# Attention in two passes: tiles for the maxima 22 ahead of the weight tiles, and maxima turned by VectorE in blocks of 32 tokens

### Which function is being tuned?

```python
q = (x @ w_q).reshape(B, S, N_HEAD, HEAD_DIM).transpose(0, 2, 1, 3)
k = (x @ w_k).reshape(B, S, N_KV_HEAD, HEAD_DIM).transpose(0, 2, 1, 3)
v = (x @ w_v).reshape(B, S, N_KV_HEAD, HEAD_DIM).transpose(0, 2, 1, 3)
q, k = _apply_rope(q), _apply_rope(k)
k, v = jnp.repeat(k, N_GROUP, axis=1), jnp.repeat(v, N_GROUP, axis=1)
scores = jnp.einsum('bhqd,bhkd->bhqk', q, k) * scale
attn = jax.nn.softmax(scores, axis=-1)
out = jnp.einsum('bhqk,bhkd->bhqd', attn, v)
out = out.transpose(0, 2, 1, 3).reshape(B, S, D_MODEL)
return out @ w_o
```

### What does the change do?

The first pass now runs a fixed 22 tiles ahead of the second: 22 tiles stand ahead of the loop, and each slot of a half (two to a `kt`) fills tile `slot + 22`. The last tile of the following half is thus filled and taken at slot 9. VectorE turns the negated maxima itself, with a transpose in blocks of 32 by 32, so TensorE's transpose and ScalarE's copy are gone. Its result holds four blocks of 32 tokens at different partitions, and SyncE sends each with a DMA of its own: 16 DMAs for a half in place of four. In the last unit, widening and projecting stand in the last half alone.

```diff
-    MIN = 16 * 2 * PARTS
+    BLOCKS = P // 32
+    MIN = 16 * 2 * 2 * BLOCKS
+    LEAD = 22
+    LAST = 2 * TILES - LEAD - 1
-        minus_m = k.sb("minus_m", [2 * G * HT, P], ctx=ctx)
+        turned = k.sb("turned", [P, 2 * G * HT], ctx=ctx)
...
+        def ahead(i, n, half, slot):
+            tile = half * TILES + slot + LEAD
+            n += tile // (2 * TILES)
+            if exists(i, n):
+                return i, n, tile // TILES % 2, tile % TILES
...
             def put_maxima(i, n, half):
-                sp.wait_ge(s["m_copied"], nth(unit(i, n) * 2 + half + 1))
+                sp.wait_ge(s["m_turned"], nth(unit(i, n) * 2 + half + 1))
                 for side in range(2):
                     for part in range(2):
                         row, first = side * SIDE + SPLIT + part, (part * 2 + side) * PAIRS * HT
-                        sp.dma_start(q2[n % 2][row:row + 1, half, :, :].bitcast(F32), minus_m[first:first + PAIRS * HT, :])\
-                          .then_inc(m_in[half], 16)
+                        shifts = q2[n % 2][row:row + 1, half, :, :].bitcast(F32)\
+                            .rearrange("a g (t b c) -> a b (g t) c", b=BLOCKS, c=32)
+                        for b in range(BLOCKS):
+                            sp.dma_start(shifts[:, b, :, :], turned[b * 32 + first:b * 32 + first + PAIRS * HT, :])\
+                              .then_inc(m_in[half], 16)
...
-            def turn_maxima(i, n, half):          # TensorE
-                ...
-                pe.transpose(maxima_ps, minus[:, :, :].rearrange("p a m -> p (a m)"), k.ident[:, :])\
-                  .then_inc(s["m_turned"], 1)
...
             def values(i, n, half, kt):
-                if kt == 0 and exists(*following(i, n, half)[:2]):
-                    pe.wait_ge(s["m_copied"], nth(u * 2 + half + 2))
-                elif kt == 0:
-                    pe.wait_ge(s["o_copied"], nth(u * 2 + half))
+                if kt == 0:
+                    after(pe, s["o_copied"], u * 2 + half)
...
+            def between(i, n, half, slot):
+                tile = ahead(i, n, half, slot)
+                if tile and slot == LAST + 1 and half == 0:
+                    pe.wait_ge(q1_in[(n + 1) % 2], nth((i + (n + 1) // 2 + 1) * (16 * units.LOADS1)))
+                if tile:
+                    pass1(*tile)
+                elif not exists(*following(i, n, half)[:2]):
+                    project_ahead(slot)
+
+            def project_ahead(slot):
+                ops = [(widen, 0)]
+                for c in range(attended.EARLY):
+                    ops += [(widen, c + 1), (project, c)] if c + 1 < attended.EARLY else [(project, c)]
+                for n, (op, c) in enumerate(ops):
+                    if slot == n * 2 * KT // len(ops):
+                        if n == 0:
+                            pe.wait_ge(s["s1_max"], nth(U * 32))
+                        op(c)
...
-            for half in range(2):
-                for m in range(TILES):
-                    if half and m == 4:
-                        turn_maxima(0, 0, 0)
-                    if half or m > 1:
-                        pe.wait_ge(s["s1_max"], nth(half * TILES + m - 1))
-                    fill(0, half, m, s1_ps[m % 2])
+            for tile in range(LEAD):
+                if tile > 1:
+                    pe.wait_ge(s["s1_max"], nth(tile - 1))
+                fill(0, tile // TILES, tile % TILES, s1_ps[tile % 2])
...
+            def turn_maxima(i, n, half):          # VectorE, after the two instructions that negate and split
+                ...
+                dve.transpose(turned[:, :], minus[:, :, :].rearrange("p a m -> p (a m)")).then_inc(s["m_turned"], 1)
             def half_unit(i, n, half, before):
-                if exists(*following(i, n, half)[:2]):
-                    split_maxima(*following(i, n, half))
-                if exists(i, n + 1):
-                    for m in range(TILES):
-                        take_maximum(i, n + 1, half, m)
+                for slot in range(TILES):
+                    tile = ahead(i, n, half, slot)
+                    if tile:
+                        take_maximum(*tile)
+                    if slot == LAST and exists(*following(i, n, half)[:2]):
+                        turn_maxima(*following(i, n, half))
...
-            def copy_maxima(i, n, half):          # ScalarE
-                ...
-                act.activation(minus_m[:, :], maxima_ps, ACT.Copy).then_inc(s["m_copied"], 1)
```

More of the change, by code:

```diff
@@ L677, in attention_stage @@
     nc = k.nc
-    s = k.sems("s1_full s1_max st_full exp_done pv_done o_copied m_turned m_copied m_upper m_split "
+    s = k.sems("s1_full s1_max st_full exp_done pv_done o_copied m_turned m_upper m_split "
                "v_ready dens_set wide_ready cols_ready out_ready added inverted")
@@ L698, in attention_stage @@
         pv_ps = k.ps("pv", [P, CH], ctx)
-        maxima_ps = pv_ps[0:2 * G * HT, 0:P]
         wide_ps, out_ps = ([s1_ps[j][:, c * CH:(c + 1) * CH] for c in range(2)] for j in range(2))
@@ L824, in pass1 @@
                 fill(n, half, m, s1_ps[m % 2])
-            def turn_maxima(i, n, half):
[L828 to L831, removed]
-                pe.transpose(maxima_ps, minus[:, :, :].rearrange("p a m -> p (a m)"), k.ident[:, :])\
-                  .then_inc(s["m_turned"], 1)
             def scores(i, n, half, kt, r):
@@ L867, in project @@
                 attended.project(pe, units.w, c, out_ps[c % 2]).then_inc(s["out_ready"], 1)
-            def between(i, n, half, kt, tile):
-                step = half * KT + kt
-                if exists(i, n + 1):
[L873 to L878, removed]
+            def between(i, n, half, slot):
[15 more added lines that the diff above has]
+                        op(c)
             def half_unit(i, n, half, before):
@@ L885, in half_unit @@
                     pe.wait_ge(s["v_ready"], nth(u + 1))
[L886 to L889, removed]
                 pe.wait_ge(m_in[half], nth((u + 1) * MIN))
@@ L892, in half_unit @@
                     scores(i, n, half, kt, 0)
-                    between(i, n, half, kt, 0)
+                    between(i, n, half, 2 * kt)
                     scores(i, n, half, kt, 1)
                     scores(i, n, half, kt, 2)
-                    between(i, n, half, kt, 1)
-                    if kt == 1 and exists(*following(i, n, half)[:2]):
-                        turn_maxima(*following(i, n, half))
+                    between(i, n, half, 2 * kt + 1)
                     scores(i, n, half, kt, 3)
@@ L923, in take_maximum @@
                    .then_inc(s["s1_max"], 1)
-            def split_maxima(i, n, half):
+            def turn_maxima(i, n, half):
                 h = unit(i, n) * 2 + half
@@ L934, in split_maxima @@
                                          ALU.mult, ALU.subtract).then_inc(s["m_split"], 1)
-            def half_unit(i, n, half, before):
-                if exists(*following(i, n, half)[:2]):
-                    split_maxima(*following(i, n, half))
-                if exists(i, n + 1):
-                    for m in range(TILES):
-                        take_maximum(i, n + 1, half, m)
[L943 to L947, removed]
+                dve.wait_ge(s["m_split"], nth(h + 1))
+                if half:
+                    dve.wait_ge(m_in[0], nth((unit(i, n) + 1) * MIN))
+                else:
+                    after(dve, m_in[1], unit(i, n) * MIN)
+                dve.transpose(turned[:, :], minus[:, :, :].rearrange("p a m -> p (a m)")).then_inc(s["m_turned"], 1)
+            def half_unit(i, n, half, before):
+                for slot in range(TILES):
[4 more added lines that the diff above has]
+                        turn_maxima(*following(i, n, half))
+            for tile in range(LEAD):
+                take_maximum(0, 0, tile // TILES, tile % TILES)
+                if tile == TILES - 1:
+                    turn_maxima(0, 0, 0)
             run(dve, half_unit)
@@ L967, in copy_sums @@
                 act.activation(o_sb[half][:, :], pv_ps[:, :], ACT.Copy).then_inc(s["o_copied"], 1)
-            def copy_maxima(i, n, half):
[L971 to L976, removed]
-                act.activation(minus_m[:, :], maxima_ps, ACT.Copy).then_inc(s["m_copied"], 1)
             def half_unit(i, n, half, before):
@@ L988, in half_unit @@
                            .then_inc(s["exp_done"], 1)
-                        if kt == 1 and r == 0 and exists(*following(i, n, half)[:2]):
-                            copy_maxima(*following(i, n, half))
                     if kt == 0 and before:
                         copy_sums(i, *before)
-            copy_maxima(0, 0, 0)
             run(act, half_unit)
```

### What does the profiler show before the change?

How to read it: one execution, slowest core, us unless ns; L and a number is a source line. 1 busy time by engine, 2 the same in 40 slices (tenths; PEclk the granted TensorE clock), 3 DMA queues, 4 the chain that set the end, 5 groups by cost and what they waited for, 6 DMA issues and landing times. The chain is left out here.

```text
span 1529.8 us, 30099 instructions
## 1 busy us (share of the span) xinstructions
PE 1327.0 (87%) x8000; PEld 776.4 (51%) x8001; DVE 1092.8 (71%) x2023; ACT 893.8 (58%) x2013; POOL 316.3 (21%) x335
## 2 busy tenths in 40 slices
PE   3687999999999999999998468969996569879993
PEld 2432333333333333333333255559996356579993
DVE  4869899999999899999972376745553766535554
ACT  5420788888888888888876454425453533334551
POOL 1250000000000000000000115744443007734442
PEclk9895999999999999999999688989998679989997
DMA  6954232323332333222210001122222101122225
GB/s 217 345 154 142 82 85 76 94 89 94 102 94 94 100 103 103 71 87 91 84 52 4 16 1 35 53 59 63 59 61 86 48 2 51 52 63 60 60 55 174
DMA packets 77638, 128.54 MB, mean 84 GB/s; under 512 B 17002, under 2 KB 54512, under 8 KB 75912
## 3 DMA queue, kind: packets, MB, share of 16 engines
q1 hardware_dynamic: 68864, 110.76, 24.3%
q0 software_dynamic: 8704, 16.93, 3.4%
HBM read 65.75 MB, written 62.40 MB: 84 GB/s over the span
## 5 line engine op out<-in xcount | busy, mean ns | idle before, releaser
L922 DVE TENSOR_REDUCE attend_maxima<-attend_s 128x1 f32<-128x1024 f32 x512 | 601.8, 1220 | 62.7 <-PE attend_s L816 59.8
L987 ACT ACTIVATE attend_weights<-attend_st 128x512 f32<-128x512 f32 x1024 | 531.9, 599 | 129.8 <-PE attend_st L841 126.8
L841 PE MATMUL attend_st<-mix_q,mix_k 64*128 64x512 f32 x1024 | 370.5, 448 | 3.2 <-ACT attend_weights L987 2.0
L841 PEld LDWEIGHTS attend_st<-mix_q,mix_k 64*128 64x128 f32 x1024 | 169.1, 185 | 325.9 <-ACT attend_weights L987 295.1
L816 PE MATMUL attend_s<-mix_k,mix_q 64*128 64x512 f32 x1024 | 311.6, 465 | 16.4 <-DVE attend_maxima L922 10.7
L853 PE MATMUL attend_pv<-attend_weights,attend_v 128*32 128x512 f32 x2048 | 273.6, 606 | 1.7
L1588 POOL DMA_INDIRECT results<-moe_y,moe_index x144 | 141.3, 982 | 186.9 <-DVE moe_y L1366 180.7
L1349 DVE TENSOR_TENSOR moe_hidden<-moe_silu,moe_up 128x352 f32<-128x352 f32 x144 | 75.1, 521 | 125.0 <-ACT moe_silu L1554 123.3
L1554 ACT ACTIVATE moe_silu<-moe_gate 128x352 f32<-128x352 f32 x144 | 66.9, 464 | 148.5 <-PE moe_up L1459 148.5
L816 PEld LDWEIGHTS attend_s<-mix_k,mix_q 64*128 64x128 f32 x1024 | 126.8, 191 | 48.2 <-DVE attend_maxima L922 31.9
L797 POOL COPY attend_v<-mix_values 128x256 f32 (+1 forms) x16 | 6.4, 400 | 606.7 <-PE attend_pv L853 605.4
(11 more groups left out here) (207 smaller groups left out, 1817.3 us busy)
## 6 DMA issues: line engine op xcount, KB each, us to landing
regions<-filler SPq DMA_DIRECT2D x58, 585.0 KB, 4.8
mix_q<-query_halves SPq DMA_DIRECT2D x64, 256.0 KB
moe_rows<-regions SPq DMA_DIRECT2D x144, 65.0 KB, 1.8
mix_q<-query_halves SPq DMA_DIRECT2D x128, 64.0 KB
mix_pairs<-results SPq DMA_DIRECT2D x8, 1024.0 KB, 8.5
query_halves<-mix_q_parts SPq DMA_DIRECT2D x16, 256.0 KB, 4.2
mix_k<-key_halves SPq DMA_DIRECT2D x64, 64.0 KB
attended_sums<-attend_o_sb SPq DMA_DIRECT2D x128, 18.0 KB
```

Of the source, the lines that this page charges most:

```text
L841: pe.matmul(st_ps[m % BANKS][:, :], k2[n % 2][rows, kt * P:(kt + 1) * P], q2[n % 2][rows, half, g, :], start=True, stop=True).then_inc(s[" ...
L922: dve.reduce_max(maxima[:, half, r % 2, r // 2, t:t + 1], s1_ps[m % 2][:, :], AX.X)\
L987: act.activation(weights[kt % 2][:, r, :], st_ps[(kt * 4 + r) % BANKS][:, :], ACT.Exp, scale=SCALE)\
```

### How fast was the old version?

| | before |
|---|---|
| time, median of 3 | 1534.05 us |
| profiled execution: its time, and its span | 1531.6 us, 1529.8 us |
| attention stage, first first-pass matmul to last values matmul | about 115 to 839 us |
| TensorE busy in 200 to 700 us | 498.6 of 500 us |
| mean granted TensorE clock, whole span | 0.932 of full speed |
| exponentials (L987), 1024 of 128x512 | 599 ns each |
| row maxima (L922), 512 of 128x1024 | 1220 ns each |
| idle of TensorE before first-pass matmuls (L816) | 16.4 us in the whole stage |

### What was expected?

TensorE sets the loop's pace; the path of the maxima was expected to replace it. 1534 + 200 (stops) + 90 (clock) - 9 (transposes) + 6 (start, last unit) = 1821, taken as 1810 us, 8 in 10 between 1610 and 1870.

### Faster or slower?

Change in run time: +14.3%.

The changed kernel takes 1751.87 us (median of 4 runs, 1751.60 to 1752.85) against 1533.67 us for the kernel before: a ratio of 1.1426, 95% interval 1.1413 to 1.1440, or 218 us more. The profiled execution has a span of 1751.0 us and a mean granted TensorE clock of 0.873 of full speed (0.932 before).

What follows compares the result with a forecast made beforehand.

Steps and rivals of the forecast that it cites:

- Sixteen issues at 0.69 us each take 11 us: SyncE's issue of a half's maxima: 16 DMAs at the price of the earlier four, 0.69 us each, take 11 us.
- The maxima leave 15 us into a half and land 1.8 us after the last issue, so TensorE stops for some 6.5 us: At 31 half boundaries: maxima complete near 28 us, TensorE done at 21.1, idle some 6.5 us each, about +200 us.
- A stop of that length makes most halves start at 1.2 GHz, for 3 us each: TensorE's clock after each 6.5 us stop: most halves start slow, losing about 3 us a half, +90 us.
- The clock holds if the stop is short: TensorE's clock at boundaries: with a stop of 2.5 us it was to stay at full speed.
- the way to 1605 us: Milder case at SyncE: 0.43 us per DMA issue, stop 2.5 us, clock holds, about 1605 us; no chance of its own.
- Fewer tiles ahead of the loop gain nothing, since SyncE issues the first maxima only at 141 us: Ahead of the loop: ten tiles fewer, but with 16 DMAs the first scores start near 154, 3 us later.
- TensorE's transposes are worth 9 us: In the loop: TensorE's transposes go, 31 x 0.28 us, -9 us.
- Twelve operations in one half cost 3 us: In the last unit: twelve operations of 1.1 us crowd into one half, about +3 us.
- 1520 us, the time forecast for a loop without stops: Rival at SyncE: issue under 0.25 us per DMA, all land inside the half, waits vanish, about 1520 us; faster had 0.04.

### Why was the prediction right on the direction and the cause, and too high by 58 us?

The forecast was 1810 us (1610 to 1870), slower; measured were 1751.87 us, ratio 1.1426. The work goes in halves of a unit, 512 queries each, and every half needs its maxima in the query operand before its scores can start. The main cause was named: sixteen DMAs for the maxima of a half, issued one after another by SyncE once the last of its 16 tiles is taken (slot 9 of the half before), end after TensorE is done with that half, so that it stops at every boundary and resumes at a lower clock. With the same bytes merged into eight DMAs, and the rest of the change kept, the kernel took 1531.29 us, against 1533.43 us for the kernel before (ratio 0.9988, interval 0.9976 to 1.0000), TensorE waited for the maxima only 7.7 us in all, and the granted clock was 1.00 through the loop: the number of DMAs carries the whole loss.

- *Sixteen issues at 0.69 us each take 11 us.* Right: 10.8 us, 0.675 us each. The price came from four DMAs of 4 KB, and the new ones carry 1 KB; it did not fall with the size, and with 2 KB in each it was 0.67 us. The DMA engines moved 2 GB/s meanwhile, a share of 0.01.
- *The maxima leave 15 us into a half and land 1.8 us after the last issue, so TensorE stops for some 6.5 us.* The mechanism is right, the size too large. The 1.8 us to land was read from a load of 64 KB (1.9 us), not from the maxima's own DMAs; here TensorE goes on 1.16 us after the last issue. In an undisturbed half (that of the kernel with eight DMAs) the maxima leave after 14.5 us (486.50 to 500.96). The stop is 5.36 us on the mean of 31 boundaries, 166 us against 200 forecast.
- *A stop of that length makes most halves start at 1.2 GHz, for 3 us each.* It does, at all 31 boundaries, but costs 1.6 us: a half is 28.0 us, 21.1 of work at full clock and 5.4 of stop. This is the term most off: about 52 us in the whole stage (what the loop and the last unit leave over once stops, gains and crowding are taken out) against 90. The forecast took the loss from the stretch of 5 to 9 us that the clock needed to come back at other places; here it was back 3.3 to 6.5 us after work resumed, 4.7 on the mean of the loop (12.9 at the last boundary). Nor is that stretch lost by half: the first block of 128 keys behind a stop took 4.06 us, all at 1.2 GHz, against 2.60 at full clock, 1.46 us lost and not 2.03. Why it loses less than half was not tested.
- *The clock holds if the stop is short*, which the way to 1605 us assumed at a stop of 2.5 us. Wrong: with twelve DMAs the stop was 2.7 us, yet the clock fell at 29 of 31 boundaries, between 1.3 and 4.8 us after the stop began, more often than not when TensorE was at work again, and the kernel took 1668.60 us rather than 1605. At the two boundaries where it held, the half took 23.80 us, against 25.4 on the mean of all. The forecast read the 3.5 and 4.4 us of two idle stretches as a limit; they were two draws. The page "TensorE: Matmul & The Clock Gate" of the Trainium skill (Part 1) says that the gate counts freely, without starting afresh with the kernel, so that the moment of a change depends on where in that count the work falls. The scatter of 1.3 to 4.8 us agrees with it, though no run shifted a stop to test it.
- *Fewer tiles ahead of the loop gain nothing, since SyncE issues the first maxima only at 141 us.* Right in kind: +1.6 us rather than +3. The ten tiles did leave, but the first scores wait 12.5 us for sixteen DMAs; with eight they start 3.6 us earlier than in the kernel before.
- *TensorE's transposes are worth 9 us.* With eight DMAs the 15 units ahead of the last took 633.0 us against 637.4: 4.4 us, half of it.
- *Twelve operations in one half cost 3 us.* The last unit took 55.2 us with eight DMAs against 50.4 before, 4.8 us more; a dip of the clock of about 3 us (0.50 at 807 to 809 us of that trace) lies in it, and the two were not separated.

The last three, -3.6, -4.4 and +4.8, come to -3.2 us, which is why the kernel with eight DMAs is at best 2 us faster than before and not the 13 that 1520 us, the time forecast for a loop without stops, would make: what the tiles ahead gain is given back in the last unit. They are read from stretches of the profiles; no run had the lead of 22 tiles or the turn by VectorE alone. In the changed kernel the terms are +166 (stops), +52 (clock), +2, +5 and -4, before rounding 220 us. The forecast's two large terms erred the same way, by 34 and 38 us, so that the total was too high by 58 us and stayed inside a range 260 us wide.

The turn by VectorE in 32-token blocks is what made sixteen of four. The Trainium skill says on the page "VectorE: DVE Perf Modes" (The three transpose paths) that this transpose turns each 32x32 block by itself, so the result isn't one whole transpose; the trace agrees, with a result of 128x32 from an operand of 128x32, four blocks for one matrix of maxima. VectorE's 0.21 us replaced 0.29 us of TensorE and 0.27 us of ScalarE, and put 8.1 us more on SyncE at each half. SyncE's queue then needed about 42 us of issue in a unit that TensorE does in 42: with the turn nine slots earlier (31 tiles ahead) the stops at one boundary in two stayed (1616.29 us, one run), and with the maxima also moved ahead of the loads the loads came late instead (1626.82 us, one run).

### What carries over to other kernels?

Count DMAs, not bytes, when a small result is scattered: with 0.67 us of issue each, a transpose that leaves its result in four places can cost more on the issuing queue than it saves on two engines. For each queue, add up the issue time between the moment the data are ready and the moment they are needed, with what stands ahead in its order, and compare it with the slack; when the order is changed, do the same for what is pushed back. On TensorE price each stop at a boundary with its slow restart, even a stop under 3 us (here stops of 2.7 us cost 1.6 us more each on the mean), and test a lead (tiles ahead) against that slack and not against the engines' load alone.

### What did the runs show of the hardware?

- SyncE's issue of a DMA between two on-chip tiles took 0.67 to 0.69 us with 1, 2 and 4 KB, while a load of 32 or 64 KB (L412, L426) took 0.32 to 0.38 and a store of 18 KB (L643) 0.43; the loads of queries (L415, L429) took 0.70 to 0.87. The size in bytes doesn't order them; what does was not tried.
- The Trainium skill says in "DMA: Bandwidth & Descriptors" (Issuing engines are not separate DMA queues) that the time to issue a DMA is usually small beside the DMA itself, and that issuing from several engines saves that time alone. Here it is not small: 0.675 us for each, 10.8 us for sixteen, and 1.16 us from the last issue to TensorE's next matmul. Whether a second issuing engine would help was not tried.
- The granted clock fell between 1.3 and 4.8 us after TensorE stopped. Behind the stops of 2.7 us that was in 17 of 29 cases only after it had resumed, and at two boundaries not at all. In the loop the slow stretch was as long behind short stops as behind long ones, 3.4 to 6.8 us of work against 3.3 to 6.5, and cost the same, 1.6 us on the mean behind stops of 2.7 us and of 5.4.
